# First layer's probabilities transposed by 128 columns across heads, first two batches' steps among the preparation, other orders of the steps

## What was changed

The scores of the first layer are kept with each quarter of the heads (4 x 77 = 308 columns) padded by 12 zeroed columns to 320, so that a row tile has 1280 columns, ten chunks of 128. Each chunk is transposed whole; a chunk holds parts of up to three heads. `v0` gets 128 rows and two slots for each pair of heads, zero outside of the rows of the head, and twelve transfers a batch fill it in place of two. `a_o` multiplies the two chunks in which a pair of heads lies. The copies of ScalarE are three for a row tile (4, 4 and 2 chunks) in place of four. The loads of the context are split in six, the written beginning covers steps of batches 0 and 1 of the first layer and some of batch 0 of the second (`name@1` is batch 1), three turns in place of two are written out ahead of the loop, and the orders of all engines are new.

```diff
--- before.py
+++ after.py
@@ -36,6 +36,10 @@
 EXPO = 0x7F800000
 QH = H // 4
 N_CONST = 6
+ROW = 320
+NCH = 4 * ROW // P
+V_LOADS = 16 * 12
+GROUPS = ((0, 4), (4, 8), (8, NCH))
...
-        v0 = sb("v0", [K, H // 2, 4 * DK0])
+        v0 = sb("v0", [P, 2 * H // 2, 2 * DK0])
...
-        pa = area(0, (T, H * K))
-        ptA = area(2464, (H, S))[0:K]
+        pa = area(0, (T, 4, ROW))
+        ptA = area(2560, (NCH, S))
...
+        pa4 = [pa[:, t, :, 0:QH * K].rearrange("p r (h k) -> p r h k", k=K) for t in range(T)]
+        pb4 = [pbf[:, t, :].rearrange("p (r h k) -> p r h k", r=4, k=K) for t in range(T)]
...
+            if name == "a_s0@1":
+                E["scores1"] = at
...
-            last = 2
-            first = [n for n in begin.split() if n not in prepare]
-            assert set(first) <= set(step) and set(prepare) <= set(begin.split())
-            for name in begin.split():
-                if name in prepare:
-                    prepare[name]()
+            last = 3
+            words = [(n, int(k or 0)) for n, _, k in (word.partition("@") for word in begin.split())]
+            first = [(n, k) for n, k in words if n not in prepare]
+            assert {n for n, _ in first} <= set(step) and set(prepare) <= {n for n, _ in words}
+            offset = dict(order)
+            assert all(k < last - offset[n] for n, k in first)
+            for n, k in words:
+                if n in prepare:
+                    prepare[n]()
                 else:
-                    step[name](0)
+                    step[n](k)
...
-                for name, o in order:
-                    if 0 <= i - o < B and not (name in first and i == o):
-                        step[name](i - o)
+                for n, o in order:
+                    if 0 <= i - o < B and (n, i - o) not in first:
+                        step[n](i - o)
...
                 sp.dma_start(ident[:, :], ident_c).then_inc(ld_id, 16)
+                sp.dma_start(xa[:, :, :], x[0].rearrange("(t p) d -> p t d", p=P)).then_inc(xa_in, 16)
                 flat = ctxt.rearrange("b k d -> (b k) d")
-                sp.dma_start(ctx_n[:, 0:NT - 1, :], flat[0:(NT - 1) * P].rearrange("(n p) d -> p n d", p=P)).then_inc(ld_ctx, 16)
-                sp.dma_start(ctx_n[0:RT, NT - 1, :], flat[(NT - 1) * P:B * K]).then_inc(ld_ctx, 16)
-                sp.dma_start(xa[:, :, :], x[0].rearrange("(t p) d -> p t d", p=P)).then_inc(xa_in, 16)
+                for n in range(4):
+                    sp.dma_start(ctx_n[:, 2 * n:2 * n + 2, :], flat[2 * n * P:(2 * n + 2) * P].rearrange("(n p) d -> p n d", p=P)
+                                 ).then_inc(ld_ctx[n], 16)
+                sp.dma_start(ctx_n[:, NT - 2, :], flat[(NT - 2) * P:(NT - 1) * P]).then_inc(ld_ctx[4], 16)
+                sp.dma_start(ctx_n[0:RT, NT - 1, :], flat[(NT - 1) * P:B * K]).then_inc(ld_tail, 16)
...
-                for e in range(2):
-                    sp.dma_start(v0[:, :, 48 * e:48 * e + 16], scr_v0[i].rearrange("k (h e n) -> k h e n", e=2, n=DK0)[:, :, e, :]
-                                 ).then_inc(a.v_in, 16)
+                values = scr_v0[i].rearrange("k (h n) -> k h n", n=DK0)
+                for q in range(2):
+                    for c in range(2):
+                        u = 2 * q + c
+                        for e in range(2):
+                            row, k = ROW * q + 2 * K * c + K * e, 0
+                            while k < K:
+                                m, p = (row + k) // P, (row + k) % P
+                                n = min(K - k, P - p)
+                                place = 2 * u + m - (ROW * q + 2 * K * c) // P
+                                h = 8 * c + 2 * q + e
+                                sp.dma_start(v0[p:p + n, place:place + 9:8, DK0 * e:DK0 * e + DK0], values[k:k + n, h:h + 5:4, :]
+                                             ).then_inc(a.v_in, 16)
+                                k += n
...
                     pool.wait_ge(s.rl, T * i + t + 1)
-                    p3 = p_[:, t, :].rearrange("p (h k) -> p h k", k=K)
-                    nc.gpsimd.tensor_tensor(p3, p3, bc(rl[:, t, :], 2, K), ALU.mult).then_inc(s.pn, 1)
+                    nc.gpsimd.tensor_tensor(p_[t], p_[t], bc(rl[:, t, :].rearrange("p (r h) -> p r h", r=4), 3, K), ALU.mult).then_inc(s.pn, 1)
                 return piece
...
-                    for g in range(G):
-                        pt(a, ptA, A0, A1, G * t + g, t, g)(i)
+                    for g, (m0, m1) in enumerate(GROUPS):
+                        n = len(GROUPS) * t + g
+                        act.wait_ge(a.pt_ps, 2 * len(GROUPS) * i + n + 1)
+                        copy(ptA[:, m0:m1, t * P:(t + 1) * P],
+                             (A0, A1)[n % 2][:, 0:(m1 - m0) * P].rearrange("p (m n) -> p m n", n=P), a.pt)
                 return piece
...
-                pe.wait_ge(ld_ctx, 32)
-                tiles(ctx_n, "kT")
+                tiles(ctx_n, "kT", True)
...
-                pe.wait_ge(pre_ev, E["kT"] + 5)
                 for n in range(8):
                     m, q = n // 4, n % 4
+                    pe.wait_ge(pre_ev, E["kT"] + (KB * K * (q + 1) + 2 * P - 1) // (2 * P))
...
-                            pe.wait_ge(pre_ev, (E["scores"], E["end"])[i])
+                            pe.wait_ge(pre_ev, (E["scores"], E["scores1"])[i])
...
                 def piece(i):
                     if t == 0 and not (isinstance(i, int) and i == 0):
                         pe.wait_ge(a.x2, T * i)
-                    for g in range(G):
-                        pt_group(a, pa, t, [4 * (h // 2 % 4) + 2 * (h // 8) + h % 2 for h in range(4 * g, 4 * g + 4)],
-                                 G * t + g, A0, A1, i)
+                    pe.wait_ge(a.pn, T * i + t + 1)
+                    flat = pa[:, t, :, :].rearrange("p r n -> p (r n)")
+                    for g, (m0, m1) in enumerate(GROUPS):
+                        n = len(GROUPS) * t + g
+                        if n >= 2:
+                            pe.wait_ge(a.pt, 2 * len(GROUPS) * i + n - 1)
+                        for m in range(m0, m1):
+                            last = tr((A0, A1)[n % 2][:, (m - m0) * P:(m - m0 + 1) * P], flat[:, m * P:(m + 1) * P])
+                        last.then_inc(a.pt_ps, 1)
                 return piece
 
             def a_o(i):
-                pe.wait_ge(a.pt, 8 * i + 8)
-                pe.wait_ge(a.v_in, 32 * i + 32)
+                pe.wait_ge(a.pt, 2 * len(GROUPS) * i + 2 * len(GROUPS))
+                pe.wait_ge(a.v_in, V_LOADS * i + V_LOADS)
                 for c in range(C):
                     for e in range(2):
                         for q in range(4):
-                            h = 8 * c + 2 * q + e
-                            last = mm(A0[32 * q:32 * q + 32, c * S:(c + 1) * S], v0[:, h // 2, e * 32:(e + 1) * 32], ptA[:, h, :],
-                                      e == 0, e == 1)
+                            m = (ROW * q + 2 * K * c) // P + e
+                            last = mm(A0[32 * q:32 * q + 32, c * S:(c + 1) * S], v0[:, 2 * (2 * q + c) + e, :], ptA[:, m, :], e == 0, e == 1)
                 last.then_inc(a.ot_ps, 1)
...
+                    if p_ is pa4 and isinstance(i, int) and i == 0:
+                        V.memset(pa[:, t, :, QH * K:ROW], 0.0)
                     m4 = nm[:, t, :].rearrange("p (r h) -> p r h", r=4)
                     st.did(V.tensor_reduce(out=m4, axis=AX_X, op=ALU.max, negate=True, in_=scores4))
                     st.sync()
-                    V.tensor_tensor(p_[:, t, :].rearrange("p (r h k) -> p r h k", r=4, k=K), scores4, bc(m4, 3, K),
+                    V.tensor_tensor(p_[t], scores4, bc(m4, 3, K),
...
 
 BEGIN_PE = (
-    "kT a_T k0 v0 bc kN a_q uT v1_0 v1_1 v1_2 k1_0 v1_3 a_s0 k1_1 a_s1 k1_2 g k1_3 uA k1_4 v1_4 uB a_pt0 v1_5 k1_5 "
-    "dC k1_6 v1_6 k1_7 v1_7 k1_8 a_pt1 v1_8 k1_9 a_o u a_y0 a_y1 uC k1_10 k1_11 dB v1_9 k1_12 a_fT d k1_13 a_gu0 "
-    "k1_14 a_gu1 k1_15 a_gu2 dA bvo a_gu3")
+    "kT k0 v0 uT bc a_T kN g k1_0 v1_0 a_q v1_1 dC a_s0 k1_1 a_s1 k1_2 uA k1_3 a_pt0 uB a_pt1 k1_4 a_o v1_2 a_y0 "
+    "v1_3 a_y1 k1_5 v1_4 u k1_6 v1_5 v1_6 a_fT k1_7 a_gu0 v1_7 v1_8 a_gu1 k1_8 v1_9 a_gu2 k1_9 a_gu3 uC k1_10 a_T@1 "
+    "dB k1_11 d a_q@1 k1_12 dA a_hT0 a_s0@1 k1_13 a_d0 a_s1@1 k1_14 a_hT1 k1_15 a_d1 bvo a_pt0@1 a_pt1@1 a_o@1 b_T "
+    "a_y0@1 a_y1@1 b_q0 b_q1 b_q2 b_q3 b_s0 a_fT@1 a_gu0@1 b_s1 a_gu1@1 b_pt0 a_gu2@1 b_pt1 b_pt2 a_gu3@1 b_pt3 "
+    "b_pt4 b_o0 b_pt5")
 BEGIN_ACT = (
-    "loads kT a_T k0 v0 bc kN uT load_u v1_0 a_q v1_1 v1_2 v1_3 a_s0 gates a_s1 g uA v1_4 uB a_pt0 v1_5 dC v1_6 v1_7 "
-    "a_pt1 v1_8 a_oT u uC dB v1_9 a_fT d a_gu0 a_gu1 a_gu2 dA a_gu3 bexp_ready")
+    "loads kT k0 v0 uT bc kN a_T g v1_0 load_u a_q v1_1 dC a_s0 a_s1 uA a_pt0 uB a_pt1 a_oT gates v1_2 v1_3 v1_4 u "
+    "v1_5 a_fT v1_6 a_gu0 v1_7 a_gu1 a_gu2 v1_8 a_gu3 v1_9 uC dB a_T@1 d a_q@1 dA a_hT0 a_s0@1 a_hT1 a_s1@1 a_pt0@1 "
```

(84 more changed lines are left out.)

## The computation

```python
Q = (q @ W_q).reshape(b, sq, H, DK).transpose(0, 2, 1, 3)      # layernorm(x), 256 rows
K = (k @ W_k).reshape(b, sk, H, DK).transpose(0, 2, 1, 3)      # context, 77 rows
V = (v @ W_v).reshape(b, sk, H, DK).transpose(0, 2, 1, 3)
scores = jnp.einsum('bhqd,bhkd->bhqk', Q, K) / jnp.sqrt(jnp.float32(DK))
scores = jnp.where(mask, scores, jnp.float32(-1000000000.0))
attn = jax.nn.softmax(scores, axis=-1)
out = jnp.einsum('bhqk,bhkd->bhqd', attn, V)
...
x = x + jnp.tanh(g_xattn[0]) * _L0_xattn_ref(_layernorm(x), ctx, ctx, ...)
x = x + jnp.tanh(g_ffn[0]) * _L0_ffn_ref(_layernorm(x), ...)       # weights and activations to FP4
x = x + jnp.tanh(g_xattn[1]) * _L1_xattn_ref(_layernorm(x), ctx, ctx, lengths, ...)   # 16 heads of 64
x = x + jnp.tanh(g_ffn[1]) * _L1_ffn_ref(_layernorm(x), ...)       # butterfly transforms, gelu
```

## Baseline

| | before |
|---|---|
| time, median of 3 runs (lowest, highest) | 1455.87 us (1454.66 to 1469.01) |
| the profiled execution: its time, its span | 1455.0 us, 1452.8 us |
| TensorE (PE) busy | 1330.2 us, 92% |
| TensorE weight loads (PEld) busy | 1003.1 us, 69% |
| VectorE (DVE) busy | 1054.9 us, 73% |
| ScalarE (ACT) busy | 522.5 us, 36% |
| GpSimd (POOL) busy | 325.3 us, 22% |
| DMA | 93901 packets, 52.83 MB |
| chain that ended last, by engine | PE 51%, DVE 23%, issue 14%, DMA 5%, POOL 3% |
| mean granted TensorE clock | 0.972 |

### One profiled run, no edit

The page is one execution under the profiler, slowest core; times in us unless marked ns, Lnnn a source line. Parts: engine busy times, 40 slices in busy tenths (PEclk is TensorE's granted clock), DMA queues, the critical chain, the costliest instruction groups (busy, mean ns, idle before and its releaser), DMA issues.

```text
span 1452.8 us, 24205 instructions
## 1 busy us (share of the span) xinstructions
PE 1330.2 (92%) x9044; PEld 1003.1 (69%) x9044; DVE 1054.9 (73%) x2020; ACT 522.5 (36%) x932; POOL 325.3 (22%) x297
## 2 busy tenths in 40 slices
PE   4899877799999999999999999999999999999887
PEld 3556555577777768676777777777777777777665
DVE  3578767778777878878686868687877777778531
ACT  2433312333434342434334333333434333342231
POOL 0000002222222222222223131413132222222120
PEclk8799989899999999999999999999999999999988
DMA  6348720001010000101010101010101010100000
GB/s 196 84 157 159 209 67 12 13 1 40 0 38 1 23 16 1 38 0 39 0 39 0 39 0 39 0 39 0 39 0 39 0 39 0 39 0 25 1 17 8
DMA packets 93901, 52.83 MB, mean 36 GB/s; under 512 B 64657, under 2 KB 88513, under 8 KB 93618
## 3 DMA queue, kind: packets, MB, share of 16 engines
q1 hardware_dynamic: 89778, 49.25, 13.6%
q10 hardware_dynamic: 4096, 3.22, 0.8%
HBM read 32.28 MB, written 20.18 MB: 36 GB/s over the span
## 4 chain that ended last, share of the span: by engine, by line
PE 51%; DVE 23%; issue 14%; DMA 5%; POOL 3%; ACT 2%; SPq 2%; DVEq 0%; POOLq 0%; ACTq 0%
PE psB L834 30%; PE psA L834 15%; PE psB L837 5%; DVE nm L1458 3%; DVE sm L1469 3%; DMA v<-scr_v 3%; DVE AR L1460 2%; DVE am L1265 2%; ACT AR L748 1%; POOL XB L578 1%; DVE ve_b L1584 1%; DMA xa<-in_x 1%; DVE rc L1269 1%; DVE AR L1275 1%; DVE AR L1286 1%
## 5 line engine op out<-in xcount | busy, mean ns | idle before, releaser
L588 POOL TENSOR_TENSOR AR<-AR,rl 128x1232 f32<-128x1232 f32 x64 | 143.8, 2257 | 612.1 <-DVE rl L1471 612.1
L623 ACT ACTIVATE AR<-psB 77x512 f32<-77x512 f32 (+1 forms) x288 | 160.5, 590 | 234.5 <-PE psB L837 205.7
L837 PE MATMUL psB<-ident,AR 128*77 128x128 f32 (+1 forms) x1216 | 179.1, 286 | 31.0 <-DVE xb L1475 12.6
L837 PEld LDWEIGHTS psB<-ident,AR 128*77 128x77 f32 (+1 forms) x1216 | 134.1, 147 | 87.5 <-ACT AR L623 30.8
L834 PE MATMUL psB<-wo,AR 128*128 128x256 f32 x640 | 150.1, 386 | 1.9
L834 PEld LDWEIGHTS psB<-wo,AR 128*128 128x128 f32 x640 | 118.5, 191 | 22.9 <-ACT AR L623 5.5
L748 ACT ACTIVATE AR<-AR 128x1232 f32<-128x1232 f32 x64 | 78.7, 1230 | 141.8 <-DVE AR L1460 141.8
L834 PE MATMUL psB<-AR,wexp 128*128 128x256 f32 x512 | 122.0, 389 | 0.7 <-ACT AR L623 0.7
L834 PE MATMUL psB<-wcon,AR 128*128 128x256 f32 x512 | 117.3, 382 | 0.9 <-ACT AR L813 0.9
L834 PE MATMUL psA<-xT_b,wq 128*128 128x256 f32 x512 | 113.4, 380 | 0.0
L1458 DVE TENSOR_REDUCE nm<-psA 128x16 f32<-128x1232 f32 x64 | 91.3, 1426 | 30.1 <-PE psA L834 30.1
(11 more groups left out here) (162 smaller groups left out, 2001.9 us busy)
## 6 DMA issues: line engine op xcount, KB each, us to landing
scr_k<-AR SPq DMA_DIRECT2D x24, 308.0 KB, 2.7
v<-scr_v SPq DMA_DIRECT2D x16, 308.0 KB
kr<-scr_k SPq DMA_DIRECT2D x16, 308.0 KB, 3.8
xa<-in_x SPq DMA_DIRECT2D x16, 256.0 KB, 3.7
out<-XB SPq DMA_DIRECT2D x16, 256.0 KB, 2.2
scr_v<-v SPq DMA_DIRECT2D x12, 256.0 KB, 3.5
kp<-scr_k SPq DMA_DIRECT2D x16, 154.0 KB, 3.7
scr_v<-xb SPq DMA_DIRECT2D x6, 256.0 KB, 2.9
```

Of the source, the lines that this page charges most:

```text
L588: nc.gpsimd.tensor_tensor(p3, p3, bc(rl[:, t, :], 2, K), ALU.mult).then_inc(s.pn, 1)
L623: nc.scalar.activation(dst, src, ACT.Copy).then_inc(s, 1)
L837: return nc.tensor.transpose(out_, in_, ident[0:rows, 0:rows])
```

## Measured

Faster: a run takes 5.1% less time than it did.

The changed kernel takes 1383.87 us (median of 4 runs, 1379.8 to 1388.2), against 1455.5 us before (median of 4, 1454.66 to 1469.01). The ratio is 0.9488, with a 95% interval of 0.9423 to 0.9553: 71.6 us, or 5.1%, faster. The profiled executions have spans of 1452.8 and 1377.7 us, 75.1 us apart.

A forecast was written before the change was run, and what follows sets the result against it. TensorE was taken to bound the loop, busy 383.65 of 400 us. Transposes 25, waits 17 and preparation 18 us sum to 60 us off 1455.87: 1396 us, with 1370 to 1430 holding it 8 times in 10.

The forecast's parts named there:

- The transposes, 25 us: First layer's probabilities: 32 transposes of 128x77 a batch become 20 of 128x128, 1.57 us less times 16 batches, 25 us.
- The product with the values: First layer's product with v0: claimed to keep its 16 matmuls of 256 columns.
- The waits of the loop, 17 us: TensorE's waits in the loop for v and for ScalarE's copies: 1.2 us less times 14, 17 us.
- the wait for v: TensorE waits 0.95 us a batch in the loop; loading v ahead of the store of the output was to cut it.
- the waits for ScalarE's copies: TensorE waits 0.64 us a batch in the loop; moving b_o1 was to cut this.
- The means that was named for them: In the loop's new order, b_o1 moves behind two groups of transposes.
- The preparation, 18 us: Between 200 and 300 us TensorE idles 26.4 us; steps of batches 0 and 1 there save two thirds, 18 us.
- The strongest way to a slower kernel: v0's 12 transfers a batch on SyncE's queue, exposed, or VectorE's chain: about 1500 us; chance of over 1% slower 0.03.
- the wait for xb: Wait from VectorE's chain, already 0.68 us a batch; the new order might expose that chain.

## Review

### Why the prediction was right, and which of its terms was too small

The prediction was 1396 us, within 1370 to 1430; the kernel took 1383.9. It rested on TensorE being the bound and on three terms, 25 + 17 + 18 = 60 us. The measured outcome is 71.6 us. TensorE is indeed the bound (92% busy before, 94% after), and what came off it in work and idle time came off the kernel. The profiled executions are 75.1 us apart: 34.0 us before batch 2's second residual in the first layer, 34.7 us in the 13 turns behind it, 6.4 us in the end. The largest single cause is the new beginning, priced at 18: alone it took the kernel from 1455.3 to 1422.2 us, 33 us, and with batch 1's steps and batch 0's later ones taken back out of it the changed kernel took 1407.2 us, 23 us more.

**The transposes, 25 us: right.** Put in or left out beside the new orders they are worth 1409.1 - 1383.9 = 25.2 us. The transposes of a batch with their gaps take 3.62 us in place of 5.18, 1.56 us less, where 1.57 was forecast. The product with the values takes 1.93 us in both kernels, as was said. The term leaves out that it needs the rest of the change: alone on the old kernel the transposes gave 11.7 us. TensorE then reached the transposes of the second layer's normalised rows 0.57 us before VectorE had written them, so that a turn became 1.1 us shorter and not 1.57. The beginning came no sooner either (321.2 us, before 318.6, at a granted clock of 0.89 in place of 0.92). Since the orders were part of the change, this did not hurt the sum.

**The waits of the loop, 17 us: right in number, in part by luck.** It was counted as 1.2 us a turn, the wait for v (0.95 us) and a quarter of a microsecond from the waits for ScalarE's copies. The new orders alone took the kernel to 1436.6 us, 18.6 us less, and a turn became 1.0 us shorter. The wait for v went, as was said. The waits for ScalarE's copies grew, where they were to shrink: the product with the values waited 0.33 us for the last copy in the kernel before, a wait that the prediction did not read; it waits 0.76 us with the new orders alone and 0.55 us in the changed kernel. The means that was named for them is not in the change. The step `b_o1` stood behind the two groups of transposes in the old order too; the new order only counts it to the next turn. So TensorE's idle time fell by 0.46 us a turn, and the other half of the gain came off its busy time, with the same matmuls at the same clock, which was not forecast. The 13 turns account for 12.8 of the 18.6 us; where the rest lies the traces do not settle, as the clock moves the beginning and the end by several us.

The two terms also add up better than they do apart. In the 13 turns the transposes alone gave 14.1 us and the orders alone 12.8, and the whole change 34.7, of which the beginning alone accounts for 1.3. The prediction added the parts as if each were worth the same beside the others, and the turn became 2.7 us shorter where it had 2.8. No run has the new transposes and the new beginning with the old orders.

**The preparation, 18 us: too small.** This is the term that was mis-sized. It took two thirds of TensorE's 26.4 idle us between 200 and 300 us. Up to the second residual of batch 2 TensorE was idle for 62.5 us and is now idle for 37.5, which is 25 us and not 18. Of these, 16.4 us lie behind 200 us, near the forecast; 11.0 us lie in the first 50 us, which it left out. And it did not count the clock: in the whole beginning the granted clock was 0.92 of full speed, between its levels of 1.2 and 2.4 GHz, and is 0.95 now, and TensorE's busy time is 9.0 us less with 38 matmuls fewer. Two pairs of kernels show the clock by itself. With the new beginning alone, at the same number of matmuls as before, busy time is 6.3 us less (0.96 in place of 0.92). In the changed kernel with batch 1's steps and batch 0's later ones taken out, the same 1287 matmuls are 256.1 us of busy time at 0.91, and 247.1 us at 0.95 with the steps in. The clock of this stretch varies between executions, but the two kinds do not overlap: 0.94 to 0.96 in the four kernels whose gaps are filled, 0.89 to 0.92 in the four others. Gaps that are filled pay twice here, once as the gap and once as the half clock around them. In the loop the clock is 1.00 in both kernels and nothing of this kind is to be had.

**The end of the kernel: not in the sum.** It is 6.4 us shorter (142.5 us, before 148.9), and most of that is clock and not the change. At a granted clock of 0.90 the end took 148.9 us with the old orders and 147.5 with the new ones (the changed kernel with the old transposes). At 0.92 it took 143.4 us with the old orders (the kernel before with the new beginning) and 142.5 with the new. So the orders are worth about 1 us there, and the same instructions in the same order took 148.9 and 143.4 us. Another pair with the same instructions there, the changed kernel and the one with the context loaded as before, took 142.5 and 148.0 us for it, at granted clocks of 0.92 and 0.88. These are (1 - 0.88) x 2 x 148.0 = 35.5 us and 22.8 us at the lower level, 12.7 us more for 5.5 us of time. By the Trainium skill, TensorE: Matmul & The Clock Gate, section Terms, the penalty of time at half clock is about half of it. The traces of this pair agree, with 5.5 us for an estimate of 6.4; for 148.9 and 143.4 us the estimate is 3.4, from 29.8 and 22.9 us at the lower level, and the traces have 5.5. The clock is read to hundredths, which leaves each time at the lower level uncertain by 1.5 us.

**The strongest way to a slower kernel** was that twelve transfers on one queue bring the values late. They did not: TensorE has no wait for v at all in the changed kernel, and with the transposes and their twelve transfers alone the wait for the second layer's v was 0.74 us a turn, before 0.95. Nor did the wait for xb grow: it is 0.68 us a turn in both kernels. The danger that was real was not named: in the old order the shorter transposes bring TensorE to the second layer's normalised rows too early.

The early load of the context in six pieces, a visible part of the change, brings the first matmul from 12.9 to 8.5 us and nothing at the end that stands out of the scatter: with two transfers the changed kernel took 1382.7 us (1379.9 to 1389.9), with six 1383.9 (1379.8 to 1388.2).

### What to carry to other kernels

Price a beginning by TensorE's idle time up to the first undisturbed turn of the loop, not by its worst stretch, and look at the granted clock there: the same 1287 matmuls took 9 us less of TensorE's busy time where the gaps were filled with the next steps of batches 0 and 1. Compare the ends of two kernels only at the same granted clock: the same instructions took 148.9 and 143.4 us. A lead at the first matmul or in the first batch is worth only what is still there at the second or third; follow one event of each batch through both traces. And where work is taken out ahead of a step that waits for another engine, look for who is next in line: 1.56 us taken out a turn were worth 1.17 in one order and 1.77 in another that put the step waiting for VectorE behind one that does not.

### What the runs showed of the hardware

- A float32 transpose of 77 columns costs as much as one of 128: 1.10 us for eight of either. The saving is in their number, not in the number of their columns. By the Trainium skill, TensorE: Matmul & The Clock Gate, Part 4 (PE-mode transpose), one takes about 275 ns in a kernel, measured there for bfloat16; this trace has 280 to 285 ns for the mean one in float32. They overlap: two in a row take 0.44 us, four 0.66 and eight 1.09 to 1.10, so that a further one adds about 0.11 us.
- The zeroed columns are next to free for GpSimd and VectorE, which step over them (1232 elements a row in either kernel). The mean of GpSimd's 64 multiplies by the reciprocal is 2248 ns where half of them, those of the first layer, work on padded rows, and 2257 ns where none does; the mean of VectorE's 64 sums is 1430 and 1418 ns.
- SyncE issues the small transfers into v0 in 312 ns each (median of 192), 3.7 us for the twelve of a batch; TensorE never waited for them.
- The granted clock at the end of the kernel differs between executions of the same instructions, and the time with it: 148.9 us at 0.90 and 143.4 us at 0.92, 148.0 us at 0.88 and 142.5 us at 0.92.
